# Round 0 of a three-round graph kernel: the running maxima read gathered rows from SBUF instead of PSUM

### What is the reference?

```python
# layer 0 (round 0)
theta_x = (x_dst - x_src) @ theta_w.T + theta_b
phi_x = x_src @ phi_w.T + phi_b
e = jax.nn.relu(theta_x + phi_x)
out = jax.ops.segment_max(e, dst, num_segments=x.shape[0])
...
x = _layernorm(x + out)
# layer 1 (rounds 1 and 2)
hv = x @ W_in + b_in
for W, b in ((W_u0, b_u0), (W_u1, b_u1)):
    m = jnp.concatenate([hv[src], he], axis=-1)
    m = jax.nn.relu(m @ W + b)
    msg = jax.ops.segment_max(m, dst, num_segments=n)
    hv = jnp.where(has_in, msg + hv, hv)
x = _layernorm(x + jax.nn.relu(hv @ W_ro + b_ro))
```

### What does the change do?

For the 732 steps of round 0 behind the raw ones VectorE reads the gathered row from the ring in SBUF, and waits for the gather's own semaphore. TensorE does no identity matmul there; it keeps the turning and multiplying of the 50 raw steps, the queries and the base products. `group_summed` counts only the raw groups in round 0 (`sums_to`), and GpSimd reuses a ring slot when the maxima of its group are taken (`state_done`), in all rounds.

```diff
--- before.py
+++ after.py
@@ -217,6 +217,12 @@
         def groups_to(s):
             return s // STRIDE * GROUPS + min(s % STRIDE // GS + 1, GROUPS)
 
+        def sums_to(s):
+            r, t = divmod(s, STRIDE)
+            if r == 0:
+                return min(t, RAW - 1) // GS + 1
+            return RAW // GS + (r - 1) * GROUPS + min(t // GS + 1, GROUPS)
+
         def real(t):
             return t < STEPS
 
@@ -408,10 +414,15 @@
                         pick_rows(col_no[:, :])
                     if s % SC == 0 and s >= H:
                         dve.wait_ge(stored[s // SC % NS], 16 * stores(s // SC - NS))
-                    if s % GS == 0:
-                        dve.wait_ge(group_summed, groups_to(s))
+                    if t % 2 == 0 and r == 0 and t >= RAW:
+                        dve.wait_ge(slot_filled(s), 2 * 16 * pairs_in_slot(s))
+                    elif t % 2 == 0:
+                        dve.wait_ge(group_summed, sums_to(s))
                     V.drain()
-                    edges = edge_bank(r, t)[:, t % 2 * D:(t % 2 + 1) * D]
+                    if r == 0 and t >= RAW:
+                        edges = edge_rows(s - t % 2)[:, t % 2, :]
+                    else:
+                        edges = edge_bank(r, t)[:, t % 2 * D:(t % 2 + 1) * D]
                     state = V.scalar_tensor_tensor(hist[:, s % H, :], hist[:, (s - 1) % H, :], lift[:, t:t + 1], edges,
                                                    ALU.add, ALU.max)
                     if s % GS == GS - 1:
@@ -577,7 +588,7 @@
                     s = r * STRIDE + t
                     if s % GS == 0 and s >= RAW:
                         before = ring_place(s) - G
-                        pool.wait_ge(group_summed, groups_to(before if before < G else before + SPILL))
+                        pool.wait_ge(state_done, groups_to(before if before < G else before + SPILL))
                     if s == RAW:
                         pool.wait_ge(edges_loaded, 16 * len(edge_loads))
                         for written, n in all_written(staged_written, 1):
@@ -643,7 +654,7 @@
             def load_he(r, c):
                 n = (r - 1) * HE_CHUNKS + c
                 if n >= NHE:
-                    act.wait_ge(group_summed, groups_to(STRIDE + (n - NHE + 1) * HC - 1))
+                    act.wait_ge(group_summed, sums_to(STRIDE + (n - NHE + 1) * HC - 1))
                 lo, hi = c * HC // 2 * P, min((c + 1) * HC, STEPS) // 2 * P
                 act.dma_start(he_sb[:, n % NHE, 0:hi - lo], a["he"][:, lo:hi]).then_inc(he_loaded[n % NHE], 16)
 
@@ -836,15 +847,10 @@
                     turn_no, at = g // (BODY // GS), g % (BODY // GS) * GS
                     if g == 0:
                         pe.wait_ge(product_out, NU)
-                    if g * GS >= 2 * EDGE_BANKS[0]:
+                    if 2 * EDGE_BANKS[0] <= g * GS < RAW:
                         pe.wait_ge(state_done, g - 2 * EDGE_BANKS[0] // GS + 1)
-                    for t in range(g * GS, (g + 1) * GS, 2):
-                        if t < RAW:
-                            last = multiply_raw(t // 2)
-                        else:
-                            wait_rows(t)
-                            last = T.matmul(edge_bank(0, t), ident[:, :], flat(edge_rows(t)), start=True, stop=True)
-                    last.then_inc(group_summed, 1)
+                    if g * GS < RAW:
+                        multiply_raw(g).then_inc(group_summed, 1)
                     if at == GS:
                         pick(turn_no + 1)
                     if at == BODY // 4:
```

### What does the profiler show before the change?

The page is one execution under the profiler, slowest core; times in us unless marked ns, Lnnn a source line. Parts: engine busy times, 40 slices in busy tenths (PEclk is TensorE's granted clock), DMA queues, the critical chain, the costliest instruction groups (busy, mean ns, idle before and its releaser), DMA issues.

```text
span 3253.7 us, 24361 instructions
## 1 busy us (share of the span) xinstructions
PE 2507.1 (77%) x6466; PEld 1197.0 (37%) x6466; DVE 1456.0 (45%) x3424; ACT 200.7 (6%) x447; POOL 2380.9 (73%) x2508
## 2 busy tenths in 40 slices
PE   8787666666665888777878878688888888888877
PEld 6532222222222533333333333263333333334335
DVE  2576555555555533333333333323333333333337
ACT  2100000000002500000000000010000000000005
POOL 7577777777776677777777777667777777777765
PEclk9888888888887999999999999899999999999999
DMA  8567666666665776777777777587777777777764
GB/s 284 190 226 243 223 225 222 221 221 214 213 211 174 244 245 239 250 245 241 241 241 242 241 249 246 197 283 245 247 249 248 251 249 255 241 254 247 247 210 152
DMA packets 261238, 762.04 MB, mean 234 GB/s; under 512 B 54675, under 2 KB 107774, under 8 KB 224622
## 3 DMA queue, kind: packets, MB, share of 16 engines
q0 software_dynamic: 120048, 327.78, 32.8%
q1 hardware_dynamic: 87678, 353.79, 28.4%
q10 hardware_dynamic: 53376, 78.93, 7.7%
HBM read 413.88 MB, written 346.40 MB: 234 GB/s over the span
## 4 chain that ended last, share of the span: by engine, by line
POOL 40%; DMA 21%; PE 19%; issue 15%; DVE 2%; ACT 2%; DVEq 0%; ACTq 0%; SPq 0%; POOLq 0%
POOL gath L590 39%; DMA gath<-table,src_sb 19%; PE edge_ps L869 6%; PE edge_ps L762 4%; PE edge_ps L846 4%; PE edge_ps L867 2%; PE side_ps L762 2%; POOL gath L617 1%; ACT x_sb L702 1%; DVE hist L415 1%; DMA table<-hist 1%; DMA gath<-runs,end_row 1%; DVE hist L450 1%; PE edge_ps L770 1%; ACT gath L702 1%
## 5 line engine op out<-in xcount | busy, mean ns | idle before, releaser
L590 POOL DMA_INDIRECT gath<-table,src_sb x2296 | 2173.1, 946 | 756.2 <-issue 641.9
L415 DVE SCALAR_TENSOR_TENSOR hist<-hist,lift,edge_ps 128x256 f32<-128x256 f32 x2346 | 1126.0, 480 | 1595.6 <-PE edge_ps L869 1162.4
L869 PE MATMUL edge_ps<-gath,ident 128*128 128x512 f32 x1564 | 848.1, 624 | 347.6 <-DMA gath<-table,src_sb 346.7
L867 PE MATMUL edge_ps<-w_e,he_sb 128*128 128x512 f32 x1564 | 817.9, 605 | 5.5 <-DMA he_sb<-in_he 5.0
L846 PE MATMUL edge_ps<-gath,ident 128*128 128x512 f32 x732 | 472.5, 767 | 277.4 <-DMA gath<-table,src_sb 245.1
L869 PEld LDWEIGHTS edge_ps<-gath,ident 128*128 128x128 f32 x1564 | 279.5, 193 | 829.2 <-DMA gath<-table,src_sb 600.4
L867 PEld LDWEIGHTS edge_ps<-w_e,he_sb 128*128 128x128 f32 x1564 | 296.7, 195 | 354.7 <-issue 336.3
L846 PEld LDWEIGHTS edge_ps<-gath,ident 128*128 128x128 f32 x732 | 150.6, 235 | 539.3 <-issue 270.9
L660 ACT COPY hv_sb<-side_ps 128x256 f32<-128x256 f32 x147 | 54.7, 372 | 2787.2 <-PE side_ps L764 2787.2
L617 POOL DMA_INDIRECT gath<-runs,end_row x147 | 151.8, 1032 | 49.0 <-issue 43.3
L770 PE MATMUL edge_ps<-dst_f,onehot 128*128 128x512 f32 x200 | 80.0, 525 | 13.3 <-DVE onehot L338 13.3
(11 more groups left out here) (136 smaller groups left out, 1121.6 us busy)
## 6 DMA issues: line engine op xcount, KB each, us to landing
runs<-hist SPq DMA_DIRECT2D x285, 1024.0 KB, 5.1
he_sb<-in_he ACTq DMA_DIRECT2D x194, 256.0 KB, 2.9
gath<-table,src_sb POOLq DMA_INDIRECT x2296, 3.2
table<-hist SPq DMA_DIRECT2D x72, 256.0 KB, 3.5
back_T<-x1T ACTq DMA_DIRECT2D x98, 128.0 KB, 2.3
runs<-hist SPq DMA_DIRECT2D x33, 256.0 KB, 2.9
x_sb<-in_x SPq DMA_DIRECT2D x49, 128.0 KB, 4.7
back_T<-msgT ACTq DMA_DIRECT2D x49, 128.0 KB, 2.7
```

What stands on the lines that cost most here:

```text
L415: state = V.scalar_tensor_tensor(hist[:, s % H, :], hist[:, (s - 1) % H, :], lift[:, t:t + 1], edges, ALU.add, ALU.max)
L590: pool.indirect_dma_start(gath[:, ring_place(s) % G, :], None, a["x"] if s < RAW else tables[r], bass.IndirectOffsetOnAxis(src_sb[:, t:t + ...
L867: T.matmul(bank, he_sb[:, c % NHE, at:at + P], w_e[r - 1][:, :], start=True, stop=False)
L869: last = T.matmul(bank, ident[:, :], flat(edge_rows(s)), start=False, stop=True)
```

### How long did it take before?

| | before |
|---|---|
| median time | 3252.37 us |
| profiled execution: its time / its span | 3256.34 / 3253.7 us |
| PE busy | 2507.1 us (77%) |
| DVE busy | 1456.0 us (45%) |
| POOL busy | 2380.9 us (73%) |
| L846, identity matmul of round 0, 128x512 f32 | x732, mean 767 ns |
| L415, running maximum, 128x256 f32 | x2346, mean 480 ns |
| L590, gather of one step | x2296, mean 946 ns |
| chain that ended last | POOL 40%, DMA 21%, PE 19%, issue 15% |

### Faster or slower?

Change in run time: +0.36%.

The changed kernel takes 3264.96 us (median of 8 runs, 3262.96 to 3266.76) against 3252.96 us for the kernel before measured beside it (8 runs, 3251.01 to 3256.01): a ratio of 1.0036, 95% interval 1.0025 to 1.0047. It is 12 us slower. The forecast was 34 us slower.

The account below looks back on a forecast made before the run. The prediction took GpSimd's gather issue to bound round 0 and summed 30 us of gather delay + 5 for the ring - 1 for the tail, about 34 us slower: 3286 us, 8 times in 10 between 3256 and 3325 us.

Parts of the forecast that it names:

- GpSimd bounds the round: Row loop of round 0: GpSimd issues one gather per step, every 1.25 us whatever TensorE and VectorE do.
- TensorE's 732 matmuls are off the path: Round 0: removing the 732 matmuls, 767 ns each, gives back only about 1 us, once, at the round's end.
- the delay can be read off the normalising stage: Normalising stage: a gather starting inside a two-SBUF-input instruction took 1.40 us, against 0.95 us beside a one-input one.
- The size of the delay: Round 0 gathers: new maxima block about 0.3 us each, two per pair in 2.5 us; 30 us entered the sum.
- fixed phase: Round 0: each pair's second maximum lies near a later gather's start, costing 0.1 us a pair, 37 us over 366 pairs.
- random-phase sum: Round 0: if gathers start at random phase to the maxima, 0.036 us a gather, 26 us over 732.
- The ring's later release: Early in round 0: slots come free up to six steps later, adding up to 5 us where GpSimd already waits.
- The tail: End of round 0: the last pair needs no matmul between landing and maximum, giving back about 1 us.

### Why was the prediction right in its direction and wrong in its size?

**The cause.** The kernel is 12 us slower because the maxima of round 0 now have two tensor inputs in SBUF, and such an instruction delays a gather that GpSimd starts inside it, while the gathers bound the round. With the second operand taken from PSUM again and everything else as changed, the kernel took 3252.28 us, 0.9989 of the kernel before (interval 0.9980 to 0.9998), and no gather was delayed beside a maximum. With the SBUF operand and the ring slots released by the maxima, but all of TensorE's matmuls kept, it took 3275.40 us (1.0064), and the gathers had 17.2 us of delay. The changed kernel with its maxima at half width took 3253.82 us (0.9996), and 2.5 us of delay was left of 14.5. The Trainium skill says in "SBUF — State Buffer", section "Who interferes with whom", that a VectorE instruction with two SBUF inputs contends with a GpSimd instruction that reads SBUF. The traces agree: gathers were held by up to 0.264 us beside maxima from SBUF (GpSimd takes their row numbers from SBUF), and not at all beside maxima with one operand in PSUM. The Trainium skill also says on that page, section "Summary: rules for kernel authors", that the second to issue is blocked until the first finishes; here it came free 0.36 us after the start of a maximum recorded with 0.48 us.

**That GpSimd bounds the round and TensorE's 732 matmuls are off the path: right.** Taking them out left the gap between gathers at 0.30 us; 363 us less busy TensorE gave back only a few us, in the early stage and in the tail, as told below.

**That the delay can be read off the normalising stage of the trace before: right.** There a gather inside a 512-column instruction with two SBUF inputs took 1.40 us instead of 0.95; the 256-column maxima did the same, with at most 0.264 us. The prediction read that the gather waits until about the end of the instruction. By the row itself it came free 0.56 us after the start of an instruction of 0.69 us (it started 0.11 us in and took 0.45 us too long), 0.13 us ahead of its end, and beside the maxima it was 0.36 of 0.48 us.

**The size of the delay, the step that failed.** The prediction took the second maximum of each pair to lie regularly near the start of a gather, 0.1 us a pair, 37 us in all. Into its sum it then put 30 us, between that and the 26 us of starts at random, without a reason for the 30. Measured, the excess is 14.5 us over 647 gathers, 0.022 us a gather or 0.045 us a pair; over the whole round the gathers' durations grew from 742.2 to 757.0 us, 14.8 us. There is no such fixed phase: the gathers land 2.6 to 6.5 us after their issue, and the starts of maxima between 300 and 1000 us spread over the whole 1.25 us between two gathers (of 549, 96 in the first 0.3 us after a gather's start, 147, 145 and 142 in the next three such stretches). The trace before could have shown it: its maxima start just as evenly (of 560, 136, 126, 144 and 132). The random-phase sum was already in the prediction, with 26 us; with the measured stretch of 0.264 us, in which a starting gather is held, it is 2 x 0.264 x 0.264 / 2 / 2.55 = 0.027 us a gather, 18 us for the 647, against 14.5 us measured: of the 141 gathers in the stretch more start near its end, where little delay is left. Setting the random sum aside for a phase argument from a median latency was an error, but not the only one: a cost that goes with the square of the stretch also punishes taking 0.3 for 0.264, by 29%, and even with 26 us the forecast would have been 30 us slower, since the next term was wrong as well.

**The ring's later release, put at up to 5 us: the second term that failed.** The sum took all 5 us as a cost, and the changed kernel gained 1.5 us there. With the matmuls kept the later release cost 2.8 us (the 131st gather of the round at 201.0 us instead of 198.2). With the matmuls gone that gather comes at 196.7 us, 4.3 us earlier than with them kept and 1.5 us earlier than before. In both kernels the 51st gather, the first behind the raw steps, is about 2 us late (69.7 and 69.5 us against 67.6); the gain comes in the long waits that follow, where the maxima have no TensorE to wait for: the 101st gather is 6.3 us ahead of the kernel before without the matmuls, and 1.9 us behind it with them. GpSimd's waits for the ring from 60 to 300 us (total us, times, longest us) are shorter than before, once the wait for the raw steps' matmuls is counted in (33.5 + 2.3 us against 33.3 us). Before, beside the row of 33.5 us:

```profile
POOL gath L590 <- PE edge_ps L762: 2.3, 4, 0.9
```

Changed:

```profile
POOL gath L601 <- DVE hist L426: 33.3, 17, 12.6
```

**The tail: right, but 2.0 us and not 1 us.** From the last gather of the round to the first gather of the joining 9.32 us became 7.36 us. With the matmuls kept it was 9.47 us, so that the gain comes from their absence.

**What was not in the sum.** TensorE's granted clock fell from 0.83 to 0.57, near its 1.2 GHz level, in the stretch from 300 to 1000 us, where it was busy 161 us instead of 456 us; its query matmuls of the whole kernel went from 525 to 860 ns on the mean. The stretch before and then changed (busy us and counts of PE, PEld, DVE, ACT and POOL, granted clock, DMA share, GB/s):

```profile
300.00:1000.00 700.00, 456.23 (x876) 179.32 (x875) 386.18 (x981) 13.03 (x35) 529.51 (x560) 0.83 0.65 219
```

```profile
300.00:1000.00 700.00, 161.47 (x315) 89.92 (x315) 380.13 (x957) 13.04 (x35) 532.22 (x551) 0.57 0.65 215
```

It cost nothing that shows in round 0: the kernel with the PSUM operand ran at the same 0.57 and was not slower than before, and the stage after the round took 90.4 us instead of 91.3 us.

**The sum as measured.** In the profiled executions the 131st gather of the round starts 1.5 us earlier, 14.8 us are lost from there to the last gather, the tail gives back 2.0 us and the stage behind it 0.9 us: round 1 starts 10.4 us later. The medians differ by 12.0 us. The remaining 1.6 us stay open: they are less than single runs of one kernel differ by (3262.96 to 3266.76 us), but the profiled execution with the PSUM operand also lost 2.2 us behind round 0, and the one with the matmuls kept lost none.

### What carries over to other kernels?

Where a loop is bound by gathers that GpSimd issues, the operands of VectorE's instructions matter even if VectorE is half idle: keep one of two tensor inputs in PSUM, or keep the instruction narrow: with half the columns left out, 2.5 us of the 14.5 us of delay stayed. (Splitting an instruction into two narrow ones was not tried.) Removing hundreds of microseconds of work from an engine off the path buys only a few, here 2 us in the tail and 1.5 us where the ring first fills. To size a collision of two engines, take the share of time that one blocks times half the blocked stretch (0.027 us a gather by that, 0.022 us measured), read the stretch from a row, up to where the delayed instruction came free, and claim a fixed phase only if the starts in the trace show one. Where a sum is built from an estimate, put that estimate into it and not another number.

### What did the runs show that was not expected?

The blocked stretch is not the whole recorded instruction: about 0.27 us of 0.48 us for 256 columns, and 0.13 us for 128. It lies from a little after the recorded start (in the changed kernel gathers up to 0.094 us after it were free, and from 0.097 us after it they were held) to 0.36 us after it. With 128 columns it ends at 0.22 us of 0.35 us, and with the 512 columns of the normalising stage at 0.56 us of 0.69 us: in all three it ends 0.12 to 0.13 us ahead of the recorded end.

The later release of the ring cost 2 us at once and 2.8 us by the 131st gather, as long as TensorE stood between gather and maximum. Without TensorE there the same release was no loss by the 131st gather (196.7 us against 198.2 before).
